# Routed experts by a slot list made on chip: rows fetched from a token table, results scattered to six tables

## The diff under test

The list of slots is turned round on the chip: one-hot matrices of each choice's tile of 128 slots and of its lane in the tile are multiplied on TensorE, and the product says for each slot which token row it holds (0, a row of zeros, for an empty slot). The normalized rows go to a table in DRAM in token order, each row followed by the token's 32 shares and 32 row numbers for its results. The shared expert moves into the routing stage, in eight units whose product of gate and up is made by GpSimd; its weights, and those of the first two experts, are loaded earlier. In the experts stage GpSimd fetches each expert's rows from the table with three indirect requests (128 rows of 1280 bytes each), five experts ahead, and scatters its results, already weighted by ScalarE, with three more; an empty slot's row number lies beyond the bound and is not written. Results go to six tables (rank of the expert among the token's choices), which SyncE loads with plain requests; VectorE adds them. The tables, not the input slots, are zeroed in mha. The loops over experts are written out. The busy matmuls ahead of the experts are gone. In the small layers, parts that were read by a broadcast request now are read by one 16-row request per copy.

```diff
 def stack_pair(k, kind, sp, pair, qs, ks, stacked):
-        src = k.dram["q_parts"][part, :, bass.ds(pair * 2, 2), :].rearrange("d h t -> d (h t)")
-        sp.dma_start(qs[row:row + again, cols], bc(src.unsqueeze(0), [3 - part, HD, 2 * T])).then_inc(stacked.sem, 16)
...
+def stack_copies(eng, out, parts, cols, done):
+    row = 0
+    for part in range(3):
+        for _ in range(3 - part):
+            eng.dma_start(out[row:row + HD, cols], parts[part].rearrange("d h t -> d (h t)")).then_inc(done.sem, 16)
+            row += HD
...
+class Experts:
+    def fetch_rows(self, pool, e):
+        for s in range(CT):
+            n = e * CT + s
+            pool.indirect_dma_start(out=self.rows[:, e % BUFFERS, s, :], out_offset=None, in_=slot_rows(self.k),
+                                    in_offset=bass.IndirectOffsetOnAxis(self.from_row[:, n:n + 1], 0))\
+                .then_inc(self.rows_loaded[e % BUFFERS].sem, 16)
...
 def route_stage(...)   # gpsimd
+            for u in range(len(units)):
+                m, n = units[u]
+                pool.wait_ge(silu.sem, silu.at(u + 1))
+                pool.wait_ge(up.sem, up.at(u + 1))
+                nc.gpsimd.tensor_tensor(act_t[:, m, n * BANK:(n + 1) * BANK], gate[:, u % 2, :], ups[:, u % 2, :], ALU.mult)\
+                    .then_inc(hidden.sem, 1)
+            pool.wait_ge(stored.sem, stored.at(48))
+            pool.wait_ge(rows_ready.sem, rows_ready.at(1))
+            ex.fetch_rows(nc.gpsimd, 0)
...
 # tensor
+            for u in range(EARLY):
+                unit(u)
             pe.wait_ge(chosen.sem, chosen.at(1))
...
+            for u in range(EARLY, len(units)):
+                unit(u)
+            pe.wait_ge(lanes_found.sem, lanes_found.at(1))
+            pe.wait_ge(scaled.sem, scaled.at(NT))
+            for n in range(N):
+                for part_no in range(2):
+                    last = nc.tensor.matmul(k.ps[:, LIST, 0:TILES], lane_hot[:, n, :], valued[:, part_no, n, :],
+                                            start=n == 0 and part_no == 0, stop=n == N - 1 and part_no == 1)
+            last.then_inc(listed.sem, 1)
...
 # vector
+            for half in range(2):
+                rows = slice(half * N // 2, (half + 1) * N // 2)
+                shape = [P, N // 2, TILES]
+                nc.vector.tensor_tensor(tile_hot[:, rows, :], bc(tile_f[:, rows].unsqueeze(2), shape),
+                                        bc(tile_no[:].unsqueeze(1), shape), ALU.is_equal).then_inc(tiles_found.sem, 1)
...
+            shape = [P, N, P]
+            nc.vector.tensor_tensor(lane_hot[:], bc(lane_f[:].unsqueeze(2), shape), bc(lanes[:].unsqueeze(1), shape), ALU.is_equal)\
+                .then_inc(lanes_found.sem, 1)
...
-def dispatch_stage(k, s_, col, chosen_by, slot, slot_out, slot_in, weights):
...
-            for i in range(NT):
-                for r in range(K0):
-                    n = i * K0 + r
-                    nc.gpsimd.indirect_dma_start(out=d["expert_in"], out_offset=bass.IndirectOffsetOnAxis(slot_out[:, n:n + 1], 0),
...
 def experts_stage(...)   # gpsimd
+            for e in range(1, AHEAD):
+                ex.fetch_rows(nc.gpsimd, e)
+            for e in range(E0):
+                u = e % OUT_BUFFERS
+                pool.wait_ge(placed.sem, placed.at(e + 1))
+                for nth, s in enumerate(OUT_ORDER):
+                    n = e * CT + s
+                    pool.wait_ge(copied.sem, copied.at(e * CT + nth + 1))
+                    nc.gpsimd.indirect_dma_start(out=d["expert_out"], out_offset=bass.IndirectOffsetOnAxis(ex.to_row[:, n:n + 1], 0),
+                                                 in_=y[:, u, s, :], in_offset=None, bounds_check=SLOTS - 1, oob_is_err=False)\
+                        .then_inc(sent[u].sem, 16)
+                if e + AHEAD < E0:
+                    ex.fetch_rows(nc.gpsimd, e + AHEAD)
...
 # tensor
-            keep_busy(k, BUSY_EXPERTS)
...
+            turn_rows(0)
+            for e in range(E0 + 1):
+                if e + 1 < E0:
+                    turn_rows(e + 1)
+                if e:
+                    turn_hidden(e - 1)
+                if e < E0:
+                    gate_up(e)
+                if e:
+                    project(e - 1)
...
 # scalar
+                act.wait_ge(down.sem, down.at(e + 1))
+                act.wait_ge(sent[u].sem, sent[u].at(16 * CT * (e // OUT_BUFFERS)))
+                for s in OUT_ORDER:
+                    nc.scalar.activation(y[:, u, s, :], ps[:, DOWN + s * D:DOWN + (s + 1) * D], ACT.Copy,
+                                         scale=rows[:, e % BUFFERS, s, share:share + 1]).then_inc(copied.sem, 1)
```

More of the change, by code:

```diff
@@ L301, in norm_stage, with stack_of, stack_runs @@
         weight.base += 16 * int(rms)
-def stack_pair(k, kind, sp, pair, qs, ks, stacked):
-    cols = bass.ds(pair * (2 * T), 2 * T)
+def stack_of(k, side, heads):
+    return k.dram[side + "_parts"][:, :, heads, :]
+def stack_runs(eng, out, parts, cols, done):
     row = 0
@@ L438, in _ @@
             if kind == "mqa":
[L439 to L444, removed]
+                stack_copies(sp, ks, stack_of(k, "k", bass.ds(0, 1)), slice(0, T), shared_stacked)
             stack_pair(k, kind, sp, 0, qs, ks, stacked)
@@ new lines, with slot_rows, __init__, load_in @@
+AHEAD, BUFFERS, OUT_BUFFERS = 5, 6, 4
+PAD = E0 // 2
+def slot_rows(k):
+    return k.dram["expert_in"].rearrange("a n -> (a n)")[0:(T + 1) * XW].rearrange("(t m) -> t m", m=XW)
+class Experts:
+    def __init__(self, k, st):
+        self.k = k
+        self.rows = st.sb("rows", [P, BUFFERS, CT, XW])
+        self.w_in = st.sb("expert_w_in", [P, 2, 2 * C * F0])
+        self.w_out = st.sb("expert_w_out", [FH, 2, 2 * D])
+        self.from_row, self.to_row = st.sb("from_row", [P, E0 * CT], I32), st.sb("to_row", [P, E0 * CT], I32)
+        self.rows_loaded = [k.count(f"expert_rows_loaded_{b}") for b in range(BUFFERS)]
+        self.in_loaded = [k.count(f"expert_in_loaded_{u}") for u in range(2)]
+        self.out_loaded = [k.count(f"expert_out_loaded_{u}") for u in range(2)]
+    def fetch_rows(self, pool, e):
[4 more added lines that the diff above has]
+                .then_inc(self.rows_loaded[e % BUFFERS].sem, 16)
+    def load_in(self, sp, e):
+        sp.dma_start(self.w_in[:, e % 2, :], self.k.dram["expert_w_in"][e * P:(e + 1) * P, :]).then_inc(self.in_loaded[e % 2].sem, 16)
+    def load_out(self, sp, e):
+        sp.dma_start(self.w_out[:, e % 2, :], self.k.dram["expert_w_out"][e * FH:(e + 1) * FH, :]).then_inc(self.out_loaded[e % 2].sem, 16)
+    def done(self):
+        for b in range(BUFFERS):
+            self.rows_loaded[b].base += 16 * CT * len(range(b, E0, BUFFERS))
+        for n in self.in_loaded + self.out_loaded:
+            n.base += 8 * E0
@@ L1062, in _, with unit @@
         @block.tensor
         def _(pe):
+            def unit(u):
+                m, n = units[u]
+                if u >= 2:
+                    pe.wait_ge(up.sem, up.at(u - 1))
+                for g in range(2):
+                    for c in range(C):
+                        last = nc.tensor.matmul(k.ps[0:FH, UNIT + 2 * (u % 2) + g, :], w_in[:, g, c, m * FH:(m + 1) * FH],
+                                                k.xt[:, c, n * BANK:(n + 1) * BANK], start=c == 0, stop=c == C - 1)
+                last.then_inc(made.sem, 1)
@@ new lines, in _ @@
+            pe.wait_ge(scaled.sem, scaled.at(NT))
[4 more added lines that the diff above has]
+            last.then_inc(listed.sem, 1)
+            pe.wait_ge(hidden.sem, hidden.at(len(units)))
+            for n in range(NT // 2):
+                for i in (2 * n, 2 * n + 1):
+                    for m in range(NS):
+                        last = nc.tensor.matmul(k.ps[:, DOWN[n], (i % 2) * D:(i % 2 + 1) * D], act_t[:, m, i * P:(i + 1) * P],
+                                                w_out[:, m, :], start=m == 0, stop=m == NS - 1)
+                last.then_inc(down.sem, 1)
@@ L1078, in _, with take, scale @@
         @block.scalar
         def _(act):
+            def take(u):
+                act.wait_ge(made.sem, made.at(u + 1))
+                if u >= 2:
+                    act.wait_ge(hidden.sem, hidden.at(u - 1))
+                bank = UNIT + 2 * (u % 2)
+                nc.scalar.activation(gate[:, u % 2, :], k.ps[0:FH, bank, :], ACT.Silu).then_inc(silu.sem, 1)
+                nc.scalar.copy(ups[:, u % 2, :], k.ps[0:FH, bank + 1, :]).then_inc(up.sem, 1)
+            def scale(i):
+                if i == 0:
+                    act.wait_ge(numbered.sem, numbered.at(1))
+                act.wait_ge(tiles_found.sem, tiles_found.at(2 * i // NT + 1))
+                rows = slice(i * K0, (i + 1) * K0)
+                nc.scalar.activation(valued[:, 0, rows, :], tile_hot[:, rows, :], ACT.Copy, scale=row_no[:])
+                nc.scalar.activation(valued[:, 1, rows, :], tile_hot[:, rows, :], ACT.Copy, scale=float(i * P)).then_inc(scaled.sem, 1)
@@ L1080, in _ @@
```

(147 more changed lines are left out.)

376 lines of the change are left out of this document (134 added, 242 removed).

## What the kernel has to compute

```python
def _moe_block(x2d, wg_router, w_gate, w_up, w_down, ws_gate, ws_up, ws_down):   # T=1024, D=256, E=32, TOP_K=6
    scores = jax.nn.softmax(x2d @ wg_router.T, axis=-1)
    topk_w, topk_idx = jax.lax.top_k(scores, TOP_K)
    topk_w = topk_w / (jnp.sum(topk_w, axis=-1, keepdims=True) + 1e-20)
    flat_idx = topk_idx.reshape(-1)
    pos = jnp.cumsum(jax.nn.one_hot(flat_idx, E, dtype=jnp.int32), axis=0) - 1
    pos_in_e = jnp.take_along_axis(pos, flat_idx[:, None], axis=1)[:, 0]
    C = CAP_FACTOR * (T * TOP_K // E)                      # 384 slots per expert
    valid = pos_in_e < C
    ...
    xe = jnp.zeros((E, C, D), x2d.dtype).at[flat_idx, safe_pos].add(x_rep)
    g = jnp.einsum('ecd,edf->ecf', xe, w_gate)             # F=176
    u = jnp.einsum('ecd,edf->ecf', xe, w_up)
    ye = jnp.einsum('ecf,efd->ecd', jax.nn.silu(g) * u, w_down)
    y_tok = ye[flat_idx, safe_pos] * vmask
    y = jnp.sum(y_tok.reshape(T, TOP_K, D) * topk_w[..., None], axis=1)
    sh = jax.nn.silu(x2d @ ws_gate) * (x2d @ ws_up) @ ws_down
    return y + sh
```

## Where the time went without the edit

| what | value |
|---|---|
| time, median of 3 runs | 2972.79 us (2971.81 to 2976.42) |
| time of the profiled execution | 2975.37 us |
| its span | 2973.6 us |
| PE busy | 2551.8 us (86%) |
| DVE busy | 1560.2 us (52%) |
| ACT busy | 987.1 us (33%) |
| POOL busy | 470.7 us (16%) |
| requests issued by GpSimd (queue q0) | 9216 packets, 25.18 MB |

### Its profile

The page is one execution under the profiler, slowest core; times in us unless marked ns, Lnnn a source line. Parts: engine busy times, 40 slices in busy tenths (PEclk is TensorE's granted clock), DMA queues, the critical chain, the costliest instruction groups (busy, mean ns, idle before and its releaser), DMA issues. The chain is left out here.

```text
span 2973.6 us, 36581 instructions
## 1 busy us (share of the span) xinstructions
PE 2551.8 (86%) x11832; PEld 1540.0 (52%) x11832; DVE 1560.2 (52%) x4226; ACT 987.1 (33%) x1902; POOL 470.7 (16%) x676
## 2 busy tenths in 40 slices
PE   5886799949899996799947986999999999968999
PEld 2223477724588884477722332235566666632345
DVE  5664333357567665333356745655554353536744
ACT  1451011103344542011113532541163553623531
POOL 2111500150000001500150112110021220231100
PEclk7897899969999997899977997999999999987999
DMA  3331355631000001355631102101100000022101
GB/s 133 112 120 32 112 172 175 189 96 39 18 12 15 12 11 35 109 175 172 188 92 47 30 27 79 50 19 35 52 1 24 8 17 8 1 71 53 41 22 41
DMA packets 123415, 196.68 MB, mean 66 GB/s; under 512 B 19910, under 2 KB 79814, under 8 KB 122630
## 3 DMA queue, kind: packets, MB, share of 16 engines
q1 hardware_dynamic: 83774, 129.57, 15.0%
q10 hardware_dynamic: 30280, 40.11, 3.8%
q0 software_dynamic: 9216, 25.18, 2.6%
HBM read 127.46 MB, written 62.49 MB: 64 GB/s over the span
## 5 line engine op out<-in xcount | busy, mean ns | idle before, releaser
L859 ACT ACTIVATE e<-ps 128x1024 f32<-128x1024 f32 (+3 forms) x384 | 296.4, 809 | 433.4 <-PE ps L779 432.7
L759 PE MATMUL ps<-ks,qs 96*128 96x512 bf16 (+3 forms) x768 | 256.9, 366 | 123.0 <-DMA ks<-scratch_k_parts 43.5
L875 DVE CUSTOM_DVE_ANT_0 ps<-ps,mask 128x128 f32<-128x128 f32 (+3 forms) x512 | 242.3, 507 | 121.7 <-PE ps L759 121.6
L794 PE MATMUL ps<-e,v 128*17 128x512 f32 (+3 forms) x1536 | 293.9, 506 | 0.0
L1343 PE MATMUL ps<-w_in,xt 128*128 128x352 f32 x768 | 237.8, 459 | 0.0
L779 PE MATMUL ps<-qs,ks 99*128 99x512 bf16 (+3 forms) x768 | 214.6, 342 | 21.5 <-DMA qs<-neg 20.5
L759 PEld LDWEIGHTS ps<-ks,qs 96*128 96x128 bf16 x768 | 74.0, 101 | 275.7 <-DVE raw L875 78.8
L746 POOL TENSOR_SCALAR_AFFINE_SELECT e<-e 128x256 f32<-128x256 f32 x256 | 102.9, 409 | 661.3 <-ACT e L859 661.3
L877 DVE TENSOR_REDUCE raw<-ps 128x1 f32<-128x512 f32 x256 | 175.0, 683 | 43.9 <-PE ps L759 40.5
L1353 PE MATMUL ps<-w_out,hid_t 88*128 88x256 f32 x768 | 179.0, 383 | 2.2 <-issue 2.2
L1312 POOL DMA_INDIRECT got<-scratch_expert_out,slot_in x96 | 102.2, 1065 | 488.7 <-DMA scratch_expert_out<-y 460.3
(11 more groups left out here) (284 smaller groups left out, 4552.6 us busy)
## 6 DMA issues: line engine op xcount, KB each, us to landing
rows<-scratch_expert_in SPq DMA_DIRECT2D x64, 384.0 KB, 4.4
scratch_expert_out<-y ACTq DMA_DIRECT2D x64, 384.0 KB, 4.6
w_in<-in_expert_w_in SPq DMA_DIRECT2D x64, 352.0 KB, 2.9
scratch_expert_in<-zero ACTq DMA_DIRECT2D x24, 512.0 KB, 5.7
w_out<-in_expert_w_out SPq DMA_DIRECT2D x64, 176.0 KB
qs<-scratch_q_parts SPq DMA_DIRECT2D x32, 192.0 KB
scratch_q_parts<-q SPq DMA_DIRECT2D x18, 256.0 KB
ks<-scratch_k_parts SPq DMA_DIRECT2D x24, 192.0 KB
```

The lines of the kernel that those rows point to most:

```text
L759: nc.tensor.matmul(ps[:, at:at + w], qs[0:ROWS, h * T + i * P:h * T + (i + 1) * P], keys, start=True, stop=True).then_inc(ready.sem, 1)
L794: last = nc.tensor.matmul(ps[row + u * VROWS:row + u * VROWS + HD + 1, col:col + w], v[:, j, 0 if shared_k else 2 * pair + u, :], e[:, g % ...
L859: nc.scalar.activation(e[:, g % e_ring, :, 0:w], k.ps[:, bank:bank + 2, 0:w], ACT.Exp).then_inc(e_ready.sem, 1)
L875: nc.vector.tensor_tensor_reduce(bank, bank, mask[:, BANK - w:BANK], 1.0, -3.0e38, ALU.add, ALU.max, best).then_inc(freed.sem, 1)
```

## On the chip

Faster: a run takes 3.8% less time than it did.

The kernel after takes 2859.7 us (median of 4 runs, 2858.84 to 2864.5), the kernel before 2973.39 us in the same comparison: a ratio of 0.962, 95% interval 0.9603 to 0.9636. The profiled execution's span is 2857.1 us, against 2973.6 us.

A forecast was written before the change was run, and what follows sets the result against it. TensorE was taken as the limit only inside the routed layers' expert loop, GpSimd ahead of and behind it. 2 x (37 - 5 + 20) = 104 us saved, less about 10 us, gave 2880 us, range 2845 to 2930.

The forecast's parts named there:

- Front: Routed layers, slot numbers to first turned rows: 74.5 us before; experts start 37 us after the slots, 37 us saved.
- Tail: Routed layers, behind the last expert: 30.7 us become three scatters, their landing, plain loads and adds, about 11 us; 20 us saved.
- Loop: Expert loop of each routed layer: it waits for the second expert's rows, fetched only then; 5 us back.
- The near tie in the loop: Expert loop: GpSimd's six indirect requests, 7.5 us per expert against TensorE's 7.69 us, counted as no more than TensorE's pace.
- The way to the other side: Fetches and scatters take 1.65 us, not 1.25; loop at 9.9 us per expert, 141 us longer, about 3010 us; slower: 0.07.
- The 10 us taken off for late starts: Whole sum: about 10 us taken off the 104 us saved, for late starts and waits between requests.
- the smaller stack requests I count as zero: Small attention layers, stacking of q and k: the smaller requests were claimed to change the time by zero.

## Afterwards

### Why the prediction was right, and which of its terms was not

The kernel went from 2973.4 to 2859.7 us, and 2880 us (2845 to 2930) had been forecast. The main cause is the one that was argued: in the two routed layers GpSimd's indirect requests stood where everything waited for them, ahead of the expert loop and behind it, and now stand inside the loop, where TensorE sets the pace; the shared expert, which ran beside them, now fills the waits of the routing. With the requests that stack q and k in the small attention layers put back as before, the routed layers alone gave 97.7 us of the 113.7.

- Front (from slot numbers to the first turned rows), forecast 37 us less per layer: 35.8 and 35.6 us less (74.71 to 38.92 us, 75.18 to 39.55 us). Two things had to come together, as the sum had it: the scatters left the path, and the shared expert fills the waits of the routing. With the shared expert wholly behind the slot list the front took 65.6 and 76.6 us and the kernel 2917.35 us, 57.7 us more; 56.6 us of the gain stayed. The scatters kept with the shared expert early were not run, so that half is argued.
- Tail (behind the last projection), forecast 20 us less per layer: 19.6 and 20.5 us less. The difference was right by luck, since both of its ends were some 8 us too short. The 30.7 us before ended at 639.81 us, but three more gathers follow, and the layer ends at 647.82 us, 38.7 us behind the last projection; the 11 us after are 19.2 us, among them three scatters that took 2.0 to 3.0 us beside VectorE's adds. With 48 indirect gathers per layer put back in place of plain loads, and all else as after, the tail took 69.5 us and the kernel 2966.19 us, 106.5 us more. That is over twice the 40.1 us that the tail gained, since 45 requests stood behind the last projection there and 24 before; it shows that requests on GpSimd behind the last expert are paid in full, and not that the tail gave most of the gain.
- Loop (from the first turned rows to the last projection), forecast 5 us more per layer for the second expert's rows: 7.7 and 7.5 us more. Fetching those rows one stage earlier took 5.6 and 6.9 us off, and the kernel to 2849.31 us. The wait itself was 6.3 us, and the first twelve products behind it, begun at a granted clock of 0.50, took 6.08 us in place of 3.71, which was not in the sum.
- The near tie in the loop, six requests in 7.5 us against TensorE's 7.69 us per expert, was counted as no loss. Requests came 1.29 us apart, 7.76 us per expert against 7.63 us on TensorE, so GpSimd was in truth the slower of the two by 0.13 us; fetching five experts ahead and four result buffers took it up. The way to the other side, 1.65 us a request, did not come.
- The 10 us taken off for late starts were about right: slot numbers came 1.1 and 3.3 us later than before, and the loop lost 2.6 us more per layer than forecast. The routed layers were forecast at -94 us in all; the traces show -91.9 us, and with the old stack requests put back the kernel was 97.7 us shorter than before.

The step that failed is "the smaller stack requests I count as zero". They give 16.5 us: with them undone the kernel took 2876.22 us. Not their smaller size did it: with three requests per pair of 48, 32 and 16 rows and the copies as the inner dimension in mha and mla, the kernel took 2861.75 us, 14.5 us less than with them undone. Before, the broadcast had 3 or 2 copies as its outermost dimension, and the last 5 us of these requests ran at a DMA share of 0.1 to 0.2, as much as two or three engines of 16. The trace of before held it: in mha the last of these requests had been issued at 45.5 us, and the first scores came at 55.51 us; they come at 51.06 us now. The DMA strip of that stretch before, 39 to 56 us (0.425 us a digit, the busy share of the 16 DMA engines in tenths):

```profile
DMA  6454649784675575485544322212111111000000
```

The other three small layers show the same ending before, and the four together reach their first scores 14.7 us sooner after. The prediction did not look there. Some 8 us between the two profiled spans (116.5 us apart, of which the routed layers have 91.9 and the stack requests 16.5), in mha above all, belong to neither cause with certainty; mha with equal code differed by up to 4.5 us between traces.

### What to carry to other kernels

Ask of an engine's work not how long it is but what stands beside it: GpSimd's busy time rose by 227 us and the kernel lost 114, since each request moved from a stretch that waited for it to one in which TensorE is full. When a helper engine needs as long per step as the engine that sets the pace, count the buffers and the work that the helper has before the first step, and give the first two steps their data before the loop starts. In a plain request put a dimension of 16 entries outermost rather than the 2 or 3 copies of a broadcast: here that brought the first scores of mha and the two mla 2.6 to 3.2 us sooner each.

### What the hardware showed beside this

GpSimd and VectorE slowed each other where both read the on-chip memory. GpSimd's product of 88x512 elements took 1.26 us in all 16 instances (1257 to 1276 ns) with the shared expert put behind the slot list, where VectorE had nothing to do. In the kernel after, beside VectorE's one-hot comparisons, it took up to 7.35 us:

```profile
L1171 POOL TENSOR_TENSOR act_t<-gate,ups x16: 1262/1438/7354, 261.5 to 1135.0; 88x512 f32<-88x512 f32 x16
```

The three numbers are the shortest, median and longest time in ns. VectorE's comparison that writes 6144 elements took 6.54 us, so one product waited about as long as that instruction lasts, and ScalarE, for which TensorE's list products then waited 7.01 us, had itself been held for 1.66 us of that by GpSimd's product. The five small adds that follow took 5.20 us there and 2.25 us with the shared expert behind the list, when GpSimd was idle. The Trainium skill, "SBUF — State Buffer", section "Who interferes with whom", says that a VectorE instruction with two inputs in that memory contends with a GpSimd instruction that reads it, the ports that they share being an exclusive lock. The rows agree.

Indirect requests lengthen beside such adds too, in both kernels. The three scatters of 2.0 to 3.0 us in the tail after lie beside VectorE's adds of two inputs. In the kernel before, one gather of the first layer's tail took 6.79 us in place of 0.95, while VectorE made 23 adds without a pause from 603.57 to 612.75 us:

```profile
606.78 6.79 POOL L1312 DMA_INDIRECT got<-scratch_expert_out,slot_in  x1 [0.30 <-issue]
```

In the second layer it was one of 5.24 us; both ended 0.8 us behind the last add of their row. So some of what the tail gained may be this wait; no run takes it apart.

TensorE's granted clock can fall after a short wait in one layer and not in the other: with the shared expert behind the slot list, behind the same wait of 2.56 us, the same 64 products took 14.08 us at a granted clock of 1.00 in the first routed layer and 26.05 us at 0.54 in the second.
